# Memory stage: a second PSUM bank for the odd tiles of the last group, all final clips of the last unit on VectorE, and no unread matmuls in slots that hold output products

## The diff under test

In the last group (tiles 12 to 15) the output products of tiles 13 and 15 go to bank ROWS, those of 12 and 14 stay in OUT. Tile 13 waits for the last turned rows to be read, tiles 14 and 15 wait for the addition of the tile two before, not of the one before. Unit 47 has all eight heads of its final clip on VectorE. The transposes that stand in a slot with an output product (units 9 to 12, 21 to 24, 33 to 36 and 45 to 47) lose the unread matmul ahead of each pair, 60 in all. Nothing read by anyone is dropped.

```diff
@@ -1216,6 +1216,7 @@
         SC, TB, ROWS, OUT = 0, 4, 6, 7
         scores = bank[:, SC:SC + NPAIR, :].rearrange("p b (two n) -> p (b two) n", two=2)
         spare = T["mem_arena"]
+        ending = TILES - LANES
         big = NHM * NMEM
         u = [spare[:, l * big:(l + 1) * big].rearrange("p (h n) -> p h n", h=NHM) for l in range(LANES - 1)]
         u.append(sb("r_u", [P, NHM, NMEM])[:])
@@ -1267,6 +1268,17 @@
         out_done, ostats_ready, ors_ready, x_ready = (sem(n) for n in ("out_done", "ostats_ready", "ors_ready", "x_ready"))
         block = ctx.enter_context(nc.Block())
 
+        def out_rows(a):
+
+            return bank[:, ROWS if a.tile > ending and a.tile % 2 else OUT, 0:D]
+
+        def dve_heads(a):
+
+            return tuple(range(NHM)) if a.m == UNITS - 1 else DVE_HEADS
+
+        def pool_heads(a):
+            return () if a.m == UNITS - 1 else POOL_HEADS
+
         def means(a):
 
             return moments[:, a.lane, :, 1]
@@ -1369,13 +1381,13 @@
                 if not (a.live and a.last):
                     return
                 dve.wait_ge(out_done, of_tile(a))
-                norm_stats(dve, bank[:, OUT, 0:D], ostats[:], omv[:]).then_inc(ostats_ready, 1)
+                norm_stats(dve, out_rows(a), ostats[:], omv[:]).then_inc(ostats_ready, 1)
 
             def out_norm(a):
                 if not (a.live and a.last):
                     return
                 dve.wait_ge(ors_ready, of_tile(a))
-                dve.tensor_scalar(onorm[:], bank[:, OUT, 0:D], omv[:, 0:1], ors[:, 0:1], ALU.subtract, ALU.mult)
+                dve.tensor_scalar(onorm[:], out_rows(a), omv[:, 0:1], ors[:, 0:1], ALU.subtract, ALU.mult)
                 dve.drain()
                 dve.tensor_tensor(X[:, a.tile, :], X[:, a.tile, :], onorm[:], ALU.add).then_inc(x_ready, 1)
 
@@ -1413,6 +1425,8 @@
                 tile_stats(Unit(n + 4))
                 clear(Unit(n - 4))
                 weights(Unit(n - 7), 4)
+                if n - 7 == UNITS - 1:
+                    weights(Unit(n - 7), 5, 6, 7)
                 clip(Unit(n - 6), 3, 6)
                 take_moments(Unit(n - 6), 3, 1)
                 bound(Unit(n - 4))
@@ -1585,11 +1599,14 @@
                 tile_rstd(Unit(n + 3))
                 out_rstd(Unit(n - 7))
                 newton(Unit(n - 5), 3)
-                weights(Unit(n - 5), 5)
+                if n - 5 != UNITS - 1:
+                    weights(Unit(n - 5), 5)
                 second_moment(Unit(n - 3), 0)
-                weights(Unit(n - 5), 6)
+                if n - 5 != UNITS - 1:
+                    weights(Unit(n - 5), 6)
                 newton(Unit(n - 3), 0)
-                weights(Unit(n - 5), 7)
+                if n - 5 != UNITS - 1:
+                    weights(Unit(n - 5), 7)
                 second_moment(Unit(n - 4), 2)
                 centre(Unit(n - 2))
                 square(Unit(n - 2))
@@ -1706,12 +1723,12 @@
                 for p in pairs:
                     if a.m * NPAIR + p >= 2:
                         pe.wait_ge(wT_ready, of_unit(a, NPAIR, p - 1))
-                    for _ in range(WARM[p]):
+                    for _ in range(0 if a.m and Unit(a.m - 1).last else WARM[p]):
                         pe.matmul(bank[:, TB + p % 2, 0:NMEM], ident[:], G1[:, 0, 0, :], start=True, stop=True)
-                    if any(h // 2 == p for h in DVE_HEADS):
-                        pe.wait_ge(dve_weights, of_unit(a, len(DVE_HEADS), sum(h <= 2 * p + 1 for h in DVE_HEADS)))
-                    if any(h // 2 == p for h in POOL_HEADS):
-                        pe.wait_ge(pool_weights, of_unit(a, len(POOL_HEADS), sum(h <= 2 * p + 1 for h in POOL_HEADS)))
+                    if any(h // 2 == p for h in dve_heads(a)):
+                        pe.wait_ge(dve_weights, of_unit(a, len(DVE_HEADS), sum(h <= 2 * p + 1 for h in dve_heads(a))))
+                    if any(h // 2 == p for h in pool_heads(a)):
+                        pe.wait_ge(pool_weights, of_unit(a, len(POOL_HEADS), sum(h <= 2 * p + 1 for h in pool_heads(a))))
                     for i in range(4):
                         h, piece = 2 * p + i // KN, i % KN
                         last = pe.transpose(bank[:, TB + p % 2, i * P:(i + 1) * P], u[a.lane][:, h, piece * P:(piece + 1) * P],
@@ -1723,11 +1740,15 @@
                     return
                 for p in pairs:
                     pe.wait_ge(wT_ready, of_unit(a, NPAIR, p + 1))
-                    if p == 0 and a.tile:
+                    if p == 0 and a.tile == ending + 1:
+                        pe.wait_ge(xnT_ready, TILES)
+                    elif p == 0 and a.tile > ending:
+                        pe.wait_ge(x_ready, a.tile - 1)
+                    elif p == 0 and a.tile:
                         pe.wait_ge(x_ready, a.tile)
                     for i in range(4):
                         h, piece = 2 * p + i // KN, i % KN
-                        last = pe.matmul(bank[:, OUT, 0:D], wT[:, a.lane, h, piece, :], G3[:, h, piece, :],
+                        last = pe.matmul(out_rows(a), wT[:, a.lane, h, piece, :], G3[:, h, piece, :],
                                          start=h == 0 and piece == 0, stop=h == NHM - 1 and piece == KN - 1)
                     if p == NPAIR - 1:
                         last.then_inc(out_done, 1)
```

## The program it belongs to

```python
Q = layernorm(hidden, g_state, b_state) @ Wq.T          # 8 heads, 128 each
for _ in range(3):
    scores = einsum('bhsd,hnd->bhsn', xi, K) * beta     # 256 memory slots
    w = entmax15(scores)                                # square(clip(x/2 - tau, 0))
    xi = einsum('bhsn,hnd->bhsd', w, V)
out = xi @ Wo.T
x = x + layernorm(out)
```

## The kernel as it stood

| | before |
|---|---|
| time, median of 3 | 1829.97 us (1828.99 to 1835.95) |
| span of the profiled execution | 1829.6 us, 26010 instructions |
| PE busy | 1590.3 us (87%) |
| DVE busy | 1362.5 us (74%) |
| ACT busy | 1149.7 us (63%) |
| POOL busy | 756.6 us (41%) |
| L1710, unread matmuls, x384 | 140.3 us busy |
| L1730, output products, x512 | 119.6 us busy |

### Its profile

One profiled execution on the slowest core, in us unless ns is written; L12 is line 12 of the kernel. 1 busy time (PEld: TensorE's weight loads), 2 busy tenths in 40 slices (PEclk: granted clock), 3 DMA queues, 4 the chain that ended last, 5 costly groups with the idle time before them and its releaser, 6 DMA issues. The chain is left out here.

```text
span 1829.6 us, 26010 instructions
## 1 busy us (share of the span) xinstructions
PE 1590.3 (87%) x7554; PEld 1124.3 (61%) x7554; DVE 1362.5 (74%) x3565; ACT 1149.7 (63%) x2769; POOL 756.6 (41%) x2052
## 2 busy tenths in 40 slices
PE   5799999989857889977997889878779999999987
PEld 2555657465646667766786678756645556555554
DVE  6665757572359999999999999999644466776646
ACT  3333342412148999899989998999547565665630
POOL 3504224240136776777666776777410100001000
PEclk9789999999879889999999899998999999999989
DMA  5000000000200000000000000000000000000000
GB/s 229 1 1 1 1 1 1 1 1 0 76 35 1 1 1 1 1 1 1 1 1 1 1 1 1 1 1 1 1 0 1 1 1 1 1 13 1 13 0 23
DMA packets 6717, 19.23 MB, mean 11 GB/s; under 512 B 1072, under 2 KB 4144, under 8 KB 5296
## 3 DMA queue, kind: packets, MB, share of 16 engines
q1 hardware_dynamic: 6576, 17.58, 2.6%
HBM read 15.48 MB, written 2.10 MB: 10 GB/s over the span
## 5 line engine op out<-in xcount | busy, mean ns | idle before, releaser
L1349 DVE BATCH_NORM_STATS2 r_moments<-mem_arena 128x6 f32<-128x512 f32 x576 | 382.2, 682 | 4.4 <-ACT mem_arena L1632 4.3
L1632 ACT ACTIVATE mem_arena<-mem_arena,r_shift 128x256 f32<-128x256 f32 x792 | 351.3, 514 | 32.9 <-POOL r_shift L1540 32.9
L1700 PE MATMUL r_bank<-arena,r_wT 128*128 128x256 f32 x1024 | 228.2, 381 | 7.2 <-ACT mem_arena L1632 5.5
L1700 PEld LDWEIGHTS r_bank<-arena,r_wT 128*128 128x128 f32 x1024 | 192.0, 190 | 37.1 <-issue 12.0
L1717 PE MATMUL r_bank<-ident,mem_arena 128*128 128x128 f32 x576 | 107.2, 318 | 77.4 <-DVE mem_arena L1365 77.1
L1313 DVE MAX8 r_top<-r_bank 128x8 f32<-128x256 f32 x384 | 144.0, 415 | 17.3 <-PE r_bank L1700 17.0
L2254 ACT ACTIVATE arena<-arena,e_NM 128x512 f32<-128x512 f32 (+3 forms) x256 | 134.3, 558 | 29.2 <-DVE e_NM L1942 29.2
L1717 PEld LDWEIGHTS r_bank<-ident,mem_arena 128*128 128x128 f32 x576 | 81.7, 163 | 113.0 <-DVE mem_arena L1365 100.3
L1710 PE MATMUL r_bank<-arena,ident 128*128 128x256 f32 x384 | 140.3, 452 | 3.3 <-ACT r_wT L1650 3.1
L1700 PE MATMUL r_bank<-arena,r_xnT 128*128 128x256 f32 x512 | 123.1, 402 | 19.7 <-ACT mem_arena L1632 18.3
L1942 DVE CUSTOM_DVE_ANT_0 arena<-e_banks,mask_q 128x512 f32<-128x512 f32 (+3 forms) x256 | 110.2, 485 | 28.6 <-PE e_banks L2459 28.2
(11 more groups left out here) (332 smaller groups left out, 3392.2 us busy)
## 6 DMA issues: line engine op xcount, KB each, us to landing
w<-in_w SPq DMA_DIRECT2D x3, 1024.0 KB, 14.2
out_x<-X SPq DMA_DIRECT2D x4, 512.0 KB, 2.9
X<-in_x SPq DMA_DIRECT2D x1, 1536.0 KB, 10.4
w_in<-in_w_in SPq DMA_DIRECT2D x1, 1156.0 KB, 6.4
mem_arena<-in_wq SPq DMA_DIRECT2D x1, 1024.0 KB, 17.2
mem_arena<-in_wo SPq DMA_DIRECT2D x1, 1024.0 KB, 20.8
gate<-in_gate SPq DMA_DIRECT2D x1, 1024.0 KB, 7.3
up<-in_up SPq DMA_DIRECT2D x1, 1024.0 KB, 9.3
```

Of the source, the lines that this page charges most:

```text
L1349: last = dve.bn_stats(moments[:, a.lane, 2 * p:2 * p + 2, :].rearrange("p two c -> p (two c)"), u[a.lane][:, 2 * p:2 * p + 2, :].rearrange ...
L1632: last = act.activation(u[a.lane][:, h, :], u[a.lane][:, h, :] if k else scores[:, h, :], ACT.Relu, bias=shift[:, a.lane, h:h + 1])
L1700: last = pe.matmul(scores[:, h, :], lhs, (G1 if a.first else G2)[:, h, i, :], start=i == 0, stop=i == 1)
```

## On the chip

The kernel needs nearly the same time, 0.39% less.

The changed kernel takes 1821.70 us, the median of 8 runs (1819.26 to 1825.91), against 1829.28 us (8 runs) before: 7.6 us less, a ratio of 0.9961 with a 95% interval of 0.9950 to 0.9971. That is 0.4%, inside the band of 0.5%; the forecast was 1821. In microseconds the interval is 5.3 to 9.1 less. The profiled executions, 1829.6 and 1819.4 us, lie 10.2 us apart, more than the medians do, and part of that is not the change's.

What follows compares the result with a forecast made beforehand. TensorE was taken as fullest in the middle stretches with VectorE right behind, and as the chain at the end. 1830 less 4 (middle) less 5.5 (tail) is 1820.5 us, stated as 1821; range 1815.5 to 1826.

Steps and rivals of the forecast that it cites:

- VectorE caps the middle stretches: Three middle stretches with output products: TensorE is fullest, VectorE about 97% busy; TensorE gets time to spare, VectorE loses no work.
- The size of that gain: Middle stretches of about 60 us: VectorE's idle share falls from about 3.7% to 1.7%, 1.2 us each, about 4 us in all.
- The tail: At the end TensorE is the chain: 4.1 us of waits and 4.7 us of unread matmuls go, part returns; 5.5 us expected.
- The two parts of the tail: At the end, waits for the addition to X (4.1 us) and eleven unread matmuls (4.7 us) go, 8.8 us before clip waits.
- The lower clock as the way to a slower kernel: Thinner tail: roughly 21 us of output products at half clock cost about 20 us, some 1840 us; chance of slower 0.03.
- The last clips on VectorE: Last unit's clips moved to VectorE: nearly neutral, as heads 5 to 7 are needed last on either engine.

## Looking back

### Why the prediction was right in its sum and off in two terms

The sum, 9.5 us less, was made of 4 us from the three middle stretches with output products and 5.5 us from the tail; 7.6 us were measured (5.3 to 9.1), at 1821.7 us where 1821 was forecast. That the two times are only 0.7 us apart is partly luck: the forecast started from 1829.97 us, the median of three runs, eight runs gave 1829.28, and the sum was rounded up by 0.5, so a gain 1.9 us smaller than summed shows as 0.7. The main cause is the tail, which runs from the bound of unit 47 (VectorE's TENSOR_REDUCE into r_neg) to the last addition to X: with the second bank and the late unread matmuls alone, and the early ones in place, the tail took 50.13 us instead of 55.65 and the kernel was at 0.9963 (0.9946 to 0.9980) of before, as much as the whole change (0.9961).

- **VectorE caps the middle stretches: right.** TensorE and VectorE were both busy for 96% of the first of them. With 5.6 us of unread matmuls gone from one stretch it shrank by 0.87 us, 69.74 to 68.87. When VectorE was also spared one 0.53 us instruction per output tile (the normalization of the output row, left out for tiles 0 to 11), with TensorE's work unchanged, the stretch fell to 66.33 us, and the kernel to 0.9901 (0.9878 to 0.9923) of before.
- **The size of that gain: the step that missed.** It was said that VectorE's idle share would fall from 3.7% to 1.7% of 60 us, which gave 1.2 us per stretch and 4 us in all. The trace before has neither figure: VectorE was idle for 1.18 of 38 us (3.1%) where TensorE was full and for 2.13 of 100 us (2.1%) in an ordinary stretch, and four slots last 69.7 us. From these one estimates 0.7 us per stretch and 2.1 us in all. Measured over four whole slots, the share fell from 3.6% (2.48 of 69.74 us) to 2.9% (1.99 of 68.87). That is 0.9 us per stretch, 2.7 us in all, of which some 0.7 us went back in the slots behind. The clearest is the slot behind the second group, 16.02 us at a granted clock of 0.83 instead of 15.69 us at 0.99. From unit 11 to 42 the gain is 2.0 us. Taken alone, this part of the change gave 0.9998 (0.9988 to 1.0008): its trace has the 2.0 us, and loses 1.0 in the tail and 1.0 after it.
- **The tail: mechanism right, 4.7 us in the changed kernel's trace instead of 5.5.** Three waits, 4.1 us in all, for the addition of the tile just before went, and eleven unread matmuls of 4.7 us. Waits of 1.27 and 1.43 us for the final clips came in their place, as forecast at 1 to 1.5 us each, and one of 0.53 us for ScalarE's copy of turned weights, which was not forecast. That leaves 5.6 us. The forecast's own terms leave 5.8 to 6.8; it took 5.5 and gave no reason, so that it came so near is partly luck. With the same bank and late matmuls but the early unread ones kept, the tail is 5.5 us shorter. The 0.8 us between lie at its beginning: in the 8 us after TensorE's wait of 7 us the granted clock was 0.63 in the changed kernel and 0.74 in the kernel before. In the traces it goes with the early removal but for one: the kernel with that removal alone and the one with the last clips back on GpSimd had 0.62 and 0.63, the three that keep the early unread matmuls 0.73 to 0.77, and the one that lacks them and spares VectorE the normalization 0.74. Why stays open, with one trace of each.
- **The two parts of the tail hang together, which the sum did not see.** It took waits (4.1 us) and unread matmuls (4.7 us) as two terms to be added and then cut. The bank alone took 3.6 us off the tail. The late unread matmuls alone, left out with the old waits in place, made it 1.0 us longer and the kernel 1831.13 us (1.0011, 0.9998 to 1.0023): TensorE then stood 2.0 to 2.4 us for each addition to X instead of 1.2 to 1.6, and after the first and the third of these waits the products ran slower, 16 instructions in 5.38 us instead of 3.69 (granted clock 0.75) and 32 in 8.83 instead of 7.14 (0.84). After the second they took 3.69 us as before. With the bank in place the same removal gained 1.9 us (52.01 to 50.13, with the last clips moved as well) and 16 products took 3.62 us. So without the bank the tail had no use for the removal, and with it the unread matmuls are not needed. Whether their own work holds the clock, or only the shorter waits that they leave, is not shown.
- **The lower clock as the way to a slower kernel: real, but only without the bank.** It was priced at 20 us for half clock throughout; the removal alone showed the clock falling after two of three waits and coming back, 3.4 us of slower products, and the tail 1.0 us longer in all.
- **The last clips on VectorE: called nearly neutral, and they are.** With heads 5 to 7 back on GpSimd the tail was 0.5 us longer and the kernel 1820.68 us, not distinguishable. Not for GpSimd being late: VectorE's own first clip took 0.48 instead of 0.35 us and the next stage's four rows 1.60 instead of 1.38 us while GpSimd was clipping. The Trainium skill (SBUF — State Buffer, Who interferes with whom) says that a VectorE instruction of this kind can, in some modes, take a port pair that it shares with GpSimd, and that the one that issues second is then blocked for the whole of the other's instruction. The trace agrees that the two are in each other's way, not that one is blocked: GpSimd's three clips took 3.79 us, and VectorE made these five instructions meanwhile in 2.08 instead of 1.73 us.
- **What the forecast did not know.** The profiled executions differ by another 3.3 us ahead of the first changed instruction. A kernel that differs from before only in the last group was 3.7 us ahead at unit 4, and one with the second bank alone, also only in the last group, was 1.5 us behind. So these microseconds are not the change's. They go with TensorE's clock while the stage fills: the 32 score instructions of unit 0 took 9.79 us before and 8.34 us after, and from the bound of unit 0 to that of unit 4 the granted clock was 0.78 before and 0.81 in the kernel that was 3.7 us ahead. They are the main part of why the spans differ by 10.2 us and the medians by only 7.6. What follows the last addition, the same code in every kernel, also varied, from 494.1 to 497.9 us in eight traces.

### What to carry to other kernels

Where two engines are both at 96% or more, work taken off one is worth at most the idle time of the other: here the stretch of 69.7 us had 2.48 us of it, and 5.6 us taken off gained 0.87; look for what can be taken off the second in the same slots. Unread matmuls that look like waste may be what keeps waits short and the clock up: take away the wait first (here another bank), then the matmuls, and test the removal with and without it. To compare two traces, mark one instruction per unit and take differences between marks, since phases of the clock alone moved whole spans by some 3 us.

### What the runs showed of the hardware

- Waits of TensorE of 2.06 and 2.41 us, with 7 us or more of unbroken transposes and output products ahead of each, were followed by products that ran at the lower of the two clocks for part of their time (5.38 us for 16 instructions, 8.83 us for 32). A wait of 2.04 us in the same trace was not (3.69 us for 16); nor were waits of 1.18, 1.33 and 1.56 us, after a tail filled up with unread matmuls, or of 1.28 and 1.43 us without any unread ones (3.69 us for 16 instructions and 7.14 us for 32, 1.89 us for 8). What exactly decides it was not separated.
- Identical instructions at the start of the stage, the 32 scores of unit 0, took 9.79 us in one kernel's trace and 8.25 us in another's.
- Five VectorE instructions in SBUF took 0.35 us longer, 2.08 instead of 1.73 us, beside GpSimd's three clips of 3.79 us together.
